# The prologue of an LSTM kernel: another way to the largest weight, and a first block summed without its scale

## The chip, the cores and the metric

One core of a Trainium2 chip. The metric is the device time in microseconds (us) of one execution; before the change it was 533.04 us, the median of three (532.89 to 533.62). TensorE is PE in the profile (its weight loads are PEld), VectorE is DVE, ScalarE is ACT, GpSimd is POOL, SyncE is SP.

## The reference

An LSTM over 256 steps and 8 sequences with hidden size 256, its hidden states added to `x`, and on the sum a modulated and demodulated dense layer, added again:

```
a = x_t @ Wx + b + h @ Wh                # (8, 1024): gates i, f, o, g
i, f, o = sigmoid(a[:, :768] in thirds); g = tanh(a[:, 768:])
c = f * c + i * g;  h = o * tanh(c)      # h starts as cond (8, 256), c as 0
x = x + all h
ys = cond / sqrt(256)
d  = rsqrt((ys * ys) @ (W1 * W1) + 1e-8)
out = x + ((x * ys) @ W1) * d
```

## The kernel before

Hidden units and gates lie on the partitions, 128 to a half (`h` or `k` is 0 or 1). Time goes in 16 blocks of 16 steps. For a block, the part of the gates that comes from `x` and the bias is summed by PE in PSUM for all 16 steps at once: gates i, f and g in one bank per half (`ifg_ps`), gate o of both halves in another (`o_ps`). `x` comes in rows, is transposed by PE (`turn_x`) and copied by ACT to `XT`. From the first step of a block on, PE works one such product for the next block in each step, beside the recurrence.

The recurrence (`recurrence`, L690) adds `h @ Wh` for one step into these banks: the state is split into two 16-bit parts `H_hi` and `H_lo`, the weights into `wh_hi` and `wh_lo`, and three products of parts are summed. So that the 16-bit parts lose nothing, the weights are multiplied by a power of two found from the largest absolute weight; ACT takes the factor out again (`unscale_reg`) as it works tanh on the gates. Sigmoids are worked by tanh, so gates i, f, o carry a factor one half. A step is a chain through three engines: PE products, ACT tanh (`tg`), DVE cell (`uv`, `tg`), ACT tanh (`tc`), DVE `H_hi`, and PE again. DVE's other work stands behind it in the step (`side`): the residual `R`, the modulated rows `Z`, the output.

Ahead of the loop lies the prologue. Each engine runs its own list of instructions in the order of the code, and semaphores tie them together:

- SP issues the loads of `Wh` (two halves), the bias, `Wx` (two halves) and `x` of block 1; ACT issues `cond`, `x` of block 0 and `W1`.
- PE sums `h0 @ Wh` into the banks of block 1 (`from_h0`, L736) with unscaled weights, and turns `x` of blocks 0 and 1.
- DVE takes the largest absolute weight of each partition (`row_max`, L342). POOL takes the maximum over the partitions by a library call (`partition_all_reduce`, L575). DVE then works the scale (L349 to L354), the 16-bit weights (L357, L369), half of the scaled `Wx` (L360, L361) and `h0_gates` (L365); ACT scales the other half of `Wx` (L298, L299).
- POOL splits the bias in three 16-bit parts (L586 to L592) behind its library call, and scales them (L594).
- PE sums block 0 from `XT` and scaled `Wx` (L622), and its bias (L631) once POOL has it. DVE adds `h0_gates` to the first step's column (L377, L514), ACT works tanh, and step 1 of the recurrence begins.

Of the kernel before, what the change touches and what calls it, by code (L numbers as in the profile page):

```python
# [12 lines left out]
P = 128  # L13
BT = 16
# [10 lines left out]
def lstm_modulated_residual(  # L25
# [30 lines left out]
    with ctx:  # L56
# [22 lines left out]
        bias_parts = sb("bias_parts", [3 * QUAD, P], BF16)  # L79
        bias_sel = sb("bias_sel", [3 * QUAD, ROWS, P], BF16)  # L80
        warm = sb("warm", [P, 512], BF16)
        ident = sb("ident", [P, P])

        row_max = sb("row_max", [P, KC])
        all_max = sb("all_max", [P, KC])
        top = sb("top", [P, 1])
        max_pow2 = sb("max_pow2", [P, 1])
# [3 lines left out]
        unscale = sb("unscale", [P, 1])  # L91

# [4 lines left out]
        first_gates = sb("first_gates", [P, KC, GATES, N])  # L97
        h0_gates = sb("h0_gates", [P, KC, GATES, N])
# [36 lines left out]

        h0_ps = ifg_ps[1]
# [14 lines left out]
        prep = sem("prep")  # L151
        max_ready = sem("max_ready")
        allmax_ready = sem("allmax_ready")
# [4 lines left out]
        h0_summed = sem("h0_summed")  # L158
        h0_scaled = sem("h0_scaled")
        first_summed = sem("first_summed")  # L160
        wx_scaled = [sem(f"wx_scaled{k}") for k in range(KC)]
        bias_ready = sem("bias_ready")
        scale_ready = sem("scale_ready")
        hi_ready = sem("hi_ready")
        g_hi_ready = sem("g_hi_ready")
        split_ready = sem("split_ready")
# [51 lines left out]
        def _(sp):  # L218
# [15 lines left out]
            load_x(1)  # L234
            for n in range(NB):
# [12 lines left out]
        def _(act):  # L248
            act.dma_start(cond_sb[:], cond).then_inc(cond_loaded, 16)
            act.dma_start(x_in[:, 0, :], x_rows[0:BT]).then_inc(x_loaded[0], 16)  # L250
            act.dma_start(w1_sb[:], W1.rearrange(w_view, p=P)).then_inc(w1_loaded, 16)

            def copy_xT(n, piece):

                w = KC * P // 4
                flat = XT[:, n % XT_BUFS].rearrange("p k t s -> p (k t s)")
                ins = nc.scalar.mul(flat[:, piece * w:(piece + 1) * w], xT_ps[:, piece * w:(piece + 1) * w], 2.0)
                if piece == 3:
                    ins.then_inc(XT_ready, 1)

            def side(n, s):
                if n == 1 and s == 3:
                    act.wait_ge(demod_turned, 1)
                    nc.scalar.copy(demod[:], y_ps[:, 0:D]).then_inc(demod_ready, 1)
# [8 lines left out]
            def step(n, s):  # L273
                t, q, r = n * BT + s, n % 2, s % 2
                for h in HALVES:
                    act.wait_ge(gates_ready[h], t + 1)
                    gates = first_gates[:, h, 0:3] if t == 0 else ifg_ps[q][h][:, 0:3, s, :]
                    nc.scalar.activation(tg[r][h][:, 0:3, :], gates, ACT.Tanh,  # L278
                                         scale=unscale_reg).then_inc(tg_ready[h], 1)
                act.wait_ge(o_summed, t + 1)  # L280
                gates = first_gates[:, :, 3] if t == 0 else o_ps[q][:, 0:KC, s, :]
                nc.scalar.activation(to[r][:], gates, ACT.Tanh, scale=unscale_reg)  # L282
# [10 lines left out]

            first_x(0)

            act.wait_ge(wx_loaded[0], 16)
            act.wait_ge(scale_ready, 1)
            nc.scalar.mul(wx_sb[:, 0, 0:IFO], wx_sb[:, 0, 0:IFO], scale_ifo[:]).then_inc(wx_scaled[0], 1)  # L298
            nc.scalar.mul(wx_sb[:, 0, IFO:G4], wx_sb[:, 0, IFO:G4], scale_g[:]).then_inc(wx_scaled[0], 1)  # L299

            nc.scalar.mul(wh_hi[:, :, IFO:G4], wh_sb[:, :, IFO:G4], scale_g[:]).then_inc(g_hi_ready, 1)
            first_x(1)
            act.wait_ge(w1_loaded, 16)
            nc.scalar.activation(w1_sq[:], w1_sb[:], ACT.Square).then_inc(w1_sq_ready, 1)

            unscale_reg = ctx.enter_context(act.register("unscale_reg"))
            nc.scalar.reg_load(unscale_reg, unscale[0:1, 0:1].bitcast(I32))
            for n in range(NB):
                for s in range(BT):
                    step(n, s)  # L310
# [3 lines left out]
        def _(dve):  # L314
            count = [0]

            def done(ins):

                count[0] += 1
                ins.then_inc(prep, 1)  # L320
                dve.wait_ge(prep, count[0])

            nc.vector.memset(warm[:], 0.0).then_inc(warm_set, 1)
            nc.vector.memset(bias_rows[:], 0.0).then_inc(bias_cleared, 1)
            nc.vector.memset(h0T[:].rearrange("p v k t s -> p (v k t s)"), 0.0).then_inc(h0_cleared, 1)
# [13 lines left out]
            for k in range(KC):  # L340
                dve.wait_ge(wh_loaded[k], 16)
                nc.vector.tensor_reduce(row_max[:, k:k + 1], wh_sb[:, k, :], AX.X, ALU.max,  # L342
                                        apply_absolute_value=True).then_inc(max_ready, 1)
            for k in range(KC):
# [3 lines left out]
            dve.wait_ge(allmax_ready, 1)  # L348
            done(nc.vector.tensor_reduce(top[:], all_max[:], AX.X, ALU.max))  # L349
            done(nc.vector.tensor_scalar(max_pow2[:].bitcast(I32), top[:].bitcast(I32), 0x7F800000, None, ALU.bitwise_and))  # L350
            done(nc.vector.tensor_scalar(unscale[:], max_pow2[:], 2.0 ** -30, 2.0 ** -14, ALU.max, ALU.mult))
            done(nc.vector.reciprocal(scale_w[:], unscale[:]))
            nc.vector.tensor_scalar(scale_ifo[:], scale_w[:], 0.25, None, ALU.mult)
            nc.vector.tensor_scalar(scale_g[:], scale_w[:], 0.5, None, ALU.mult).then_inc(scale_ready, 1)  # L354
            dve.wait_ge(scale_ready, 1)

            nc.vector.tensor_scalar(wh_hi[:, :, 0:IFO], wh_sb[:, :, 0:IFO], scale_ifo[:], None, ALU.mult).then_inc(hi_ready, 1)  # L357

            dve.wait_ge(wx_loaded[1], 16)
            nc.vector.tensor_scalar(wx_sb[:, 1, 0:IFO], wx_sb[:, 1, 0:IFO], scale_ifo[:], None, ALU.mult).then_inc(wx_scaled[1], 1)  # L360
            nc.vector.tensor_scalar(wx_sb[:, 1, IFO:G4], wx_sb[:, 1, IFO:G4], scale_g[:], None, ALU.mult).then_inc(wx_scaled[1], 1)  # L361

            dve.wait_ge(h0_summed, 1)
            for h in HALVES:
                nc.vector.tensor_scalar(h0_gates[:, h], h0_ps[h][:, :, 0, :], scale_w[:], None, ALU.mult).then_inc(h0_scaled, 1)  # L365
            dve.wait_ge(hi_ready, 1)
            dve.wait_ge(g_hi_ready, 1)
            for cols, scale in ((slice(0, IFO), scale_ifo), (slice(IFO, G4), scale_g)):
                nc.vector.scalar_tensor_tensor(out=wh_lo[:, :, cols], in0=wh_sb[:, :, cols], scalar=scale[:],  # L369
                                               in1=wh_hi[:, :, cols], op0=ALU.mult,  # L370
                                               op1=ALU.subtract).then_inc(split_ready, 1)

            dve.wait_ge(h0_scaled, 2)
            for h in HALVES:
                dve.wait_ge(first_summed, h + 1)
                nc.vector.tensor_tensor(first_gates[:, h, 0:3], h0_gates[:, h, 0:3], ifg_ps[0][h][:, 0:3, 0, :],  # L377
                                        ALU.add).then_inc(gates_ready[h], 1)
# [36 lines left out]
            def residual(m, k):  # L415
# [5 lines left out]
                nc.vector.tensor_tensor(R[:, k], rows(H_all[:, m % 2, k]), rows(XT[:, m % XT_BUFS, k]),  # L421
# [407 lines left out]
```

## Time and profile before

| what | value |
|---|---|
| median of three timed runs | 533.04 us |
| the profiled execution's own time | 531.76 us |
| its span, first to last instruction | 530.0 us |
| PE / DVE / ACT / POOL busy share of the span | 89% / 69% / 44% / 2% |
| mean granted TensorE clock | 0.986 of full |

The span is measured inside the execution; 1.76 us lie around it. The busy shares are means over a prologue and a loop with different limits: in the loop three engines hand one chain on, and in the prologue the engines wait for the loads and for each other. The line of 40 slices has one slice, the second (13.25 to 26.5 us), in which the granted clock is 0.5.

### The profile page before, as it was taken

What the parts mean: (1) busy time and instruction counts of PE and PEld (TensorE: products, weight loads), DVE (VectorE), ACT (ScalarE), POOL (GpSimd) and SP (SyncE); (2) the same over time, 40 slices, a digit from 0 to 9 for tenths busy, and PEclk for the clock granted to TensorE, in tenths of its full rate; (3) what the DMA queues carried; (4) which work ended last, traced back from release to release, by engine and by line L of the source; (5) the groups of instructions that cost most, each with busy time, mean ns of one, the idle gap of its engine ahead of it and who ended that gap; (6) DMA issues with size and microseconds to landing.
All of it is one profiled execution on the core that took longest, in us unless ns stands there. A gap on an engine that the chain in (4) does not pass through costs nothing.

```text
span 530.0 us, 30567 instructions
## 1 busy us (share of the span) xinstructions
PE 472.6 (89%) x13131; PEld 416.3 (79%) x13142; DVE 367.9 (69%) x2734; ACT 234.9 (44%) x1350; POOL 8.3 (2%) x21
## 2 busy tenths in 40 slices
PE   7488999999989999898999989899998989999885
PEld 4477887888878788887878878788887878888774
DVE  3467767777777777777677777767777676777765
ACT  1234444444444444444444444444444444444442
POOL 4100000000000000000000000000000000000000
PEclk9599999999999999999999999999999999999999
DMA  6000000000000000000000000000000000000000
GB/s 219 0 5 3 4 4 23 4 23 5 3 24 4 24 3 20 8 4 23 4 24 4 20 6 4 23 4 24 4 14 13 4 24 3 14 4 13 4 4 23
DMA packets 5656, 8.53 MB, mean 16 GB/s; under 512 B 624, under 2 KB 5008, under 8 KB 5520
## 3 DMA queue, kind: packets, MB, share of 16 engines
q1 hardware_dynamic: 5088, 6.18, 3.9%
q8 instruction: 103, 1.69, 1.3%
q10 hardware_dynamic: 432, 0.40, 0.3%
q14 instruction: 33, 0.27, 0.2%
HBM read 4.48 MB, written 2.10 MB: 12 GB/s over the span
## 4 chain that ended last, share of the span: by engine, by line
PE 58%; DVE 26%; issue 7%; ACT 7%; POOL 0%; POOLq 0%; DVEq 0%
PE ifg_ps L698 43%; DVE tg L388 11%; DVE uv L384 9%; ACT tg L278 6%; DVE H_hi L396 6%; PE o_ps L698 5%; PE ifg_ps L622 4%; PE y_ps L637 2%; PE o_ps L622 2%; PE o_ps L746 1%; PE turn_ps L603 1%; PE turn_ps L641 1%; DVE row_max L342 0%; PE ifg_ps L631 0%; PE y_ps L647 0%
## 5 line engine op out<-in xcount | busy, mean ns | idle before, releaser
L698 PE MATMUL ifg_ps<-H_hi,wh_hi 128*128 128x32 f16 x3060 | 195.4, 177 | 42.2 <-DVE H_hi L396 39.6
L698 PEld LDWEIGHTS ifg_ps<-H_hi,wh_hi 128*128 128x128 f16 x3060 | 147.3, 96 | 94.2 <-DVE H_hi L396 93.4
L278 ACT ACTIVATE tg<-ifg_ps 128x24 f32<-128x24 f32 x510 | 97.4, 191 | 222.4 <-PE ifg_ps L698 200.9
L698 PE MATMUL ifg_ps<-H_hi,wh_lo 128*128 128x32 f16 x3060 | 191.9, 176 | 0.0
L384 DVE SCALAR_TENSOR_TENSOR uv<-tg 128x16 f32<-128x16 f32 x512 | 87.8, 172 | 114.5 <-ACT tg L278 114.0
L698 PE MATMUL ifg_ps<-H_lo,wh_hi 128*128 128x32 f16 x3060 | 153.6, 176 | 0.0
L698 PEld LDWEIGHTS ifg_ps<-H_hi,wh_lo 128*128 128x128 f16 x3060 | 148.4, 96 | 0.0
L698 PEld LDWEIGHTS ifg_ps<-H_lo,wh_hi 128*128 128x128 f16 x3060 | 112.7, 96 | 0.0
L285 ACT ACTIVATE tc<-tg 128x8 f32<-128x8 f32 x512 | 104.6, 204 | 16.3
L622 PE MATMUL ifg_ps<-XT,wx_sb 128*128 128x128 f32 x384 | 90.2, 323 | 8.9 <-POOL bias_parts L594 4.5
L388 DVE SCALAR_TENSOR_TENSOR tg<-uv 128x8 f32<-128x8 f32 x512 | 85.4, 167 | 17.5
L396 DVE SCALAR_TENSOR_TENSOR H_hi<-to,tc 128x8 f16<-128x8 f32 x510 | 85.3, 167 | 8.2
L698 PE MATMUL o_ps<-H_hi,wh_lo 128*128 128x32 f16 x1020 | 89.5, 176 | 0.0
L698 PE MATMUL o_ps<-H_hi,wh_hi 128*128 128x32 f16 x1020 | 89.5, 176 | 0.0
L698 PE MATMUL o_ps<-H_lo,wh_hi 128*128 128x32 f16 x1020 | 89.5, 176 | 0.0
L402 DVE SCALAR_TENSOR_TENSOR H_all<-to,tc 128x8 f32<-128x8 f32 x512 | 81.3, 159 | 0.1
L409 DVE TENSOR_TENSOR H_lo<-H_all,H_hi 128x8 f16<-128x8 f32 x510 | 72.3, 163 | 0.0
L622 PEld LDWEIGHTS ifg_ps<-XT,wx_sb 128*128 128x128 f32 x384 | 59.1, 197 | 9.4 <-issue 4.7
L698 PEld LDWEIGHTS o_ps<-H_hi,wh_hi 128*128 128x128 f16 x1020 | 61.4, 96 | 0.0
L698 PEld LDWEIGHTS o_ps<-H_hi,wh_lo 128*128 128x128 f16 x1020 | 61.4, 96 | 0.0
L698 PEld LDWEIGHTS o_ps<-H_lo,wh_hi 128*128 128x128 f16 x1020 | 61.4, 96 | 0.0
L282 ACT ACTIVATE to<-o_ps 128x16 f32<-128x16 f32 x255 | 47.0, 184 | 27.8
(96 smaller groups left out, 250.3 us busy)
## 6 DMA issues: line engine op xcount, KB each, us to landing
out_dram<-o_sb SPq DMA_DIRECT2D x16, 128.0 KB, 2.3
x_in<-in_x_dram SPq DMA_DIRECT2D x15, 128.0 KB, 2.7
wh_sb<-in_L_cond_Wh_dram SPq DMA_DIRECT2D x2, 512.0 KB, 4.3
wx_sb<-in_L_cond_Wx_dram SPq DMA_DIRECT2D x2, 512.0 KB, 6.0
w_sb<-in_L_cond_weight_dram ACTq DMA_DIRECT2D x1, 256.0 KB, 6.6
x_in<-in_x_dram ACTq DMA_DIRECT2D x1, 128.0 KB, 5.3
bias_rows<-in_L_cond_b_dram SPq DMA_DIRECT2D x3, 4.0 KB
cond_sb<-in_cond_dram ACTq DMA_DIRECT2D x1, 8.0 KB
```

Source lines behind the costliest of these rows:

```text
L278: nc.scalar.activation(tg[r][h][:, 0:3, :], gates, ACT.Tanh, scale=unscale_reg).then_inc(tg_ready[h], 1)
L282: nc.scalar.activation(to[r][:], gates, ACT.Tanh, scale=unscale_reg)
L285: nc.scalar.activation(tc[r][h][:], tg[1 - r][h][:, 3, :], ACT.Tanh, scale=0.5).then_inc(tc_ready[h], 1)
L384: nc.vector.scalar_tensor_tensor(out=uv[r][h][:], in0=tg[r][h][:, 0:2, :], scalar=1.0, in1=tg[r][h][:, 2:4, :], op0=ALU.add, op1=ALU.mult) ...
L388: nc.vector.scalar_tensor_tensor(out=tg[1 - r][h][:, 3, :], in0=uv[r][h][:, 1, :], scalar=0.5, in1=uv[r][h][:, 0, :], op0=ALU.mult, op1=AL ...
L396: nc.vector.scalar_tensor_tensor(out=H_hi[h][:, w, w, :], in0=to[r][:, h, :], scalar=1.0, in1=tc[r][h][:], op0=ALU.add, op1=ALU.mult).then ...
L402: nc.vector.scalar_tensor_tensor(out=H_all[:, t // BT % 2, h, t % BT, :], in0=to[r][:, h, :], scalar=1.0, in1=tc[r][h][:], op0=ALU.add, op ...
L409: nc.vector.tensor_tensor(H_lo[h][:, w, w, :], H_all[:, t // BT % 2, h, t % BT, :], H_hi[h][:, w, w, :], ALU.subtract).then_inc(lo_made[h], 1)
L603: ins = nc.tensor.transpose(xT_ps[:, k * P:(k + 1) * P], x_in[:, n % 2, k * P:(k + 1) * P], ident[:])
L622: return nc.tensor.matmul(to.rearrange("p t s -> p (t s)"), wx_sb[:, k, cols], XT[:, n % XT_BUFS, k].rearrange("p t s -> p (t s)"), start= ...
L637: nc.tensor.matmul(y_ps[:, cols], Z[:, k], w1_sb[:, k, cols], start=(k == 0), stop=(k == KC - 1))
L698: ins = nc.tensor.matmul(to[:, window, :], w[:, k, cols], part[k][:, s % WIN], start=False, stop=True, skip_group_check=True)
```

## The change

It stays in the prologue, but for what the scale forces on the loop.

- The maximum over the partitions: DVE reduces the two halves to one column, PE transposes it into one row of PSUM, DVE reduces the row, and PE spreads the result over all partitions by a product with a row of ones.
- Block 0 is summed unscaled: `h0 @ Wh`, `x @ Wx` and the bias go into the same banks, with `XT` of block 0 times 0.5 and gate g's columns of `Wx` doubled by ACT. ACT works step 0's tanh without a factor and then multiplies steps 1 to 15 of each bank by the scale in place (`rescale`). `h0_gates` and `first_gates` are gone.
- From block 1 on the scale is in `XT` (`scale_x`), not in `Wx`. The residual takes it out again (`unscale_x`), so it becomes a three-operand instruction.
- The weights are split by half; the second half's lower part is worked inside step 0. The bias has an unscaled form and a scaled one, the latter by ACT.
- The load of `W1` moves from ACT's queue to SP's, behind `x` of block 1; its square and the four products with it move into steps 1 and 3.

```diff
+            for k in range(KC):
+                dve.wait_ge(wh_loaded[k], 16)
+                nc.vector.tensor_reduce(chunk_max[:, k:k + 1], wh_sb[:, k, :], AX.X, ALU.max,
+                                        apply_absolute_value=True).then_inc(chunk_max_ready, 1)
+            dve.wait_ge(chunk_max_ready, KC)
+            nc.vector.tensor_reduce(row_max[:], chunk_max[:], AX.X, ALU.max).then_inc(row_max_ready, 1)
+            dve.wait_ge(max_turned, 1)
+            nc.vector.tensor_reduce(top[:], max_row_ps, AX.X, ALU.max).then_inc(top_ready, 1)
...
-            pool.wait_ge(max_ready, KC)
-            nc.gpsimd.partition_all_reduce(all_max[:], row_max[:], P, bass.bass_isa.ReduceOp.max).then_inc(allmax_ready, 1)
...
-            pool.wait_ge(scale_ready, 1)
-            nc.gpsimd.tensor_scalar(bias_parts[:], bias_parts[:], scale_w[0:3 * QUAD, :], None, ALU.mult).then_inc(bias_ready, 1)
+            nc.gpsimd.tensor_copy(bias_parts[third, :], bias_rest[third, :]).then_inc(bias_ready, 1)
...
+            def rescale(bank, gates, ready):
+                late = bank[:, 0:gates, 1:BT, :].rearrange("p g t s -> p g (t s)")
+                nc.scalar.mul(late, late, scale_w[:]).then_inc(ready, 1)
...
+            for h in HALVES:
+                act.wait_ge(first_summed[h], 1)
+                nc.scalar.activation(tg[0][h][:, 0:3, :], ifg_ps[0][h][:, 0:3, 0, :], ACT.Tanh).then_inc(tg_ready[h], 1)
+                rescale(ifg_ps[0][h], 3, rescaled[h])
+                if h == 0:
+                    first_x(1)
...
+                if t == 0:
+                    split_lo(1, g_cols, scale_g)
                 side(n, s)
...
-                nc.vector.tensor_tensor(R[:, k], rows(H_all[:, m % 2, k]), rows(XT[:, m % XT_BUFS, k]),
-                                        ALU.add).then_inc(R_ready, 1)
+                nc.vector.scalar_tensor_tensor(out=R[:, k], in0=rows(XT[:, m % XT_BUFS, k]),
+                                               scalar=4.0 if m == 0 else unscale_x[:], in1=rows(H_all[:, m % 2, k]),
+                                               op0=ALU.mult, op1=ALU.add).then_inc(R_ready, 1)
...
+                if first:
+                    pe.wait_ge(hi_ready[1], 1)
+                    pe.wait_ge(lo_ready[1], 2)
                 pe.wait_ge(hi_made[1], t)
```

On VectorE, in the prologue from the squares of `ys` on, the list before was this (`ys_rep` is the modulation spread over the block's steps):

```order
L338 TENSOR_TENSOR ys_sq<-ys 128x16 [waits ys_ready]
L342 TENSOR_REDUCE row_max<-wh_sb 128x1 [waits wh_loaded0]
L342 TENSOR_REDUCE row_max<-wh_sb 128x1 [waits wh_loaded1]
L345 TENSOR_SCALAR ys_rep<-ys 128x128 x2
L349 TENSOR_REDUCE top<-all_max 128x1 [waits allmax_ready]
L350 TENSOR_SCALAR max_pow<-top 128x1 [waits prep]
L351 TENSOR_SCALAR unscale<-max_pow 128x1 [waits prep]
```

and now it is this:

```order
L358 TENSOR_TENSOR ys_sq<-ys 128x16 [waits ys_ready]
L361 TENSOR_SCALAR ys_rep<-ys 128x128 x2
L365 TENSOR_REDUCE chunk_max<-wh_sb 128x1 [waits wh_loaded0]
L365 TENSOR_REDUCE chunk_max<-wh_sb 128x1 [waits wh_loaded1]
L368 TENSOR_REDUCE row_max<-chunk_max 128x1 [waits chunk_max_ready]
L370 TENSOR_REDUCE top<-y_ps 1x1 [waits max_turned]
L372 TENSOR_SCALAR max_pow<-top 1x1 [waits top_ready]
L375 TENSOR_SCALAR unscale<-y_ps 128x1 [waits max_spread]
```

The two `ys_rep` have moved ahead of the reduces, and the waits for POOL have become two waits for PE.

```order
L571 AFFINE_SELECT bias_sel<-bias_sel 96x256 [waits sel_ready] x2
L575 ISA
L575 ISA all_max<-row_max 128x2 [waits max_ready]
L586 CAST bias_parts<-bias_rows 96x128 [waits b_loaded]
L587 ISA
L587 TENSOR_TENSOR bias_rest<-bias_rows,bias_parts 96x128 [waits pool_prep]
```

and now it is this:

```order
L595 AFFINE_SELECT bias_sel<-bias_sel 96x768 [waits sel_ready] x2
L595 AFFINE_SELECT bias_sel<-bias_sel 96x256
L595 AFFINE_SELECT bias_sel<-bias_sel 96x256 [waits sel_ready] x2
L608 CAST bias_parts<-bias_rows 96x128 [waits b_loaded]
L609 TENSOR_TENSOR bias_rest<-bias_rows,bias_parts 96x128 [waits pool_prep]
```

The call is gone, and with it both settings of the library behind the first select.

On TensorE, from the second half of `h0 @ Wh` to the first products of step 1, it was:

```order
L739 MATMUL ifg_ps<-h0T,wh_sb 128x128 [waits wh_loaded1]
L739 MATMUL ifg_ps<-h0T,wh_sb 128x128 x7
L603 MATMUL turn_ps<-ident,x_in 128x128 [waits x_loaded1,XT_ready]
...
L622 MATMUL ifg_ps<-XT,wx_sb 128x128 [waits bias_ready,sel_ready,wx_scaled1]
L622 MATMUL ifg_ps<-XT,wx_sb 128x128 x2
L631 MATMUL ifg_ps<-bias_sel,bias_parts 128x128 x3
...
L622 MATMUL ifg_ps<-XT,wx_sb 128x128 [waits XT_ready,h0_scaled]
L698 MATMUL ifg_ps<-H_hi,wh_hi 128x32 [waits hi_made0,split_ready]
```

and now it is:

```order
L798 MATMUL y_ps<-ident,row_max 1x128 [waits row_max_ready]
L772 MATMUL ifg_ps<-h0T,wh_sb 128x128 [waits wh_loaded1]
L772 MATMUL ifg_ps<-h0T,wh_sb 128x128 x2
L804 MATMUL y_ps<-max_pow,ones 128x1 [waits ones_ready,max_pow2_ready]
...
L642 MATMUL ifg_ps<-XT,wx_sb 128x128 [waits wx_loaded0,sel_ready,XT_ready]
...
L652 MATMUL ifg_ps<-bias_sel,bias_parts 128x128 [waits bias_ready]
...
L722 MATMUL ifg_ps<-H_hi,wh_hi 128x32 [waits rescaled0,lo_ready0,hi_made0,g_hi_ready,hi_ready0]
...
L722 MATMUL ifg_ps<-H_hi,wh_hi 128x32 [waits hi_made1,lo_ready1,hi_ready1]
```

The transposed maximum and its spreading stand inside the products of `h0`, the products of block 0 wait for the loads and no longer for the scale, and the weights' split is waited for at step 1, its second half only in front of the third group of products.

## Rows read from the trace of the kernel before

**Rows 1.** The page's chain that ended last, shares by engine.

```profile
PE 58%; DVE 26%; issue 7%; ACT 7%; POOL 0%; POOLq 0%; DVEq 0%
```

**Rows 2.** Chain of the first 40 us: start us, us, engine, tile, line.

```profile
5.67 2.27 DVE row_max L342 x2
7.94 5.03 issue
...
13.63 7.25 issue
20.88 0.43 POOL bias_rest L587
...
22.87 0.70 POOLq L56
...
23.70 1.62 PE ifg_ps L622 x6
25.32 0.32 PE ifg_ps L631 x3
...
28.34 0.22 ACT to L282
...
28.99 1.05 PE ifg_ps L698 x36
```

**Rows 3.** Stretches: length, busy us of PE, PEld, DVE, ACT, POOL; clock; DMA.

```profile
10.00:14.00 4.00, 0.46 (x3) 0.20 (x2) 0.52 (x4) 0.00 (x0) 0.59 (x2) 0.98 0.17 53
14.00:24.00 10.00, 4.08 (x17) 3.82 (x18) 4.92 (x10) 2.91 (x8) 2.31 (x6) 0.50 0.00 0
24.00:28.00 4.00, 4.00 (x25) 3.86 (x25) 0.64 (x4) 0.45 (x2) 0.00 (x0) 0.56 0.00 0
28.00:60.00 32.00, 28.10 (x814) 24.98 (x813) 22.56 (x177) 14.55 (x83) 0.00 (x0) 1.00 0.02 4
```

**Rows 4.** POOL's instructions in time: start us, us, instruction, [idle before].

```profile
2.77 4.33 POOL L571 TENSOR_SCALAR_AFFINE_SELECT bias_sel<-bias_sel 96x768 bf16<-96x768 bf16 x6
...
13.22 0.33 POOL L586 CAST bias_parts<-bias_rows 96x128 bf16<-96x128 f32 x1
```

**Rows 5.** DVE's instructions in time, first 30 us.

```profile
4.94 0.73 DVE L338 TENSOR_TENSOR ys_sq<-ys 128x16 f32<-128x16 f32 x1
...
7.85 0.35 DVE L345 TENSOR_SCALAR ys_rep<-ys 128x128 f32<-128x128 f32 x2
13.37 0.16 DVE L349 TENSOR_REDUCE top<-all_max 128x1 f32<-128x2 f32 x1 [5.18 <-POOL all_max L575]
...
14.21 0.14 DVE L354 TENSOR_SCALAR scale_g<-scale_w 128x1 f32<-128x1 f32 x1
14.39 1.02 DVE L357 TENSOR_SCALAR wh_hi<-wh_sb,scale_ifo 128x1536 f16<-128x1536 f32 x1
...
16.51 1.82 DVE L369 SCALAR_TENSOR_TENSOR wh_lo<-wh_sb,scale_ifo,wh_hi 128x1536 f16<-128x1536 f32 x1
18.25 0.74 DVE L369 SCALAR_TENSOR_TENSOR wh_lo<-wh_sb,scale_g,wh_hi 128x512 f16<-128x512 f32 x1
...
29.02 0.28 DVE L409 TENSOR_TENSOR H_lo<-H_all,H_hi 128x8 f16<-128x8 f32 x2
```

**Rows 6.** PE's instructions in time; a 32-bit product has two records.

```profile
8.10 1.95 PE L739 MATMUL ifg_ps<-h0T,wh_sb 128*128 128x128 f32 x16
10.57 0.41 PE L603 MATMUL turn_ps<-ident,x_in 128*128 128x128 f32 x2 [0.52 <-DMA x_in<-in_x_dram]
```

**Rows 7.** Groups of instructions: count | busy us, mean ns | idle before.

```profile
L421 DVE TENSOR_TENSOR R<-H_all,XT 128x128 f32<-128x128 f32 x30 | 8.8, 292 | 0.3 <-issue 0.3
...
L461 DVE TENSOR_TENSOR root_sq<-root 128x16 f32<-128x16 f32 x4 | 0.7, 168 | 0.0
...
L299 ACT ACTIVATE wx_sb<-wx_sb,scale_g 128x256 f32<-128x256 f32 x1 | 0.5, 492 | 0.0
...
L264 ACT COPY demod<-y_ps 128x256 f32<-128x256 f32 x1 | 0.4, 354 | 0.0
```

More of the change, by code:

```diff
@@ L82, in lstm_modulated_residual @@
         ident = sb("ident", [P, P])
[L84 to L87, printed above, removed]
+        ones = sb("ones", [1, P])
+        chunk_max = sb("chunk_max", [P, KC])
+        row_max = sb("row_max", [P, 1])
+        top = sb("top", [1, 1])
+        max_pow2 = sb("max_pow2", [1, 1])
         scale_w = sb("scale_w", [P, 1])
@@ L261, in side @@
             def side(n, s):
+                if n == 0 and s == 1:
+                    act.wait_ge(w1_loaded, 16)
+                    nc.scalar.activation(w1_sq[:], w1_sb[:], ACT.Square).then_inc(w1_sq_ready, 1)
                 if n == 1 and s == 3:
@@ L308, in _ @@
+            nc.scalar.activation(to[0][:], o_ps[0][:, 0:KC, 0, :], ACT.Tanh)
+            for h in HALVES:
+                act.wait_ge(c_ready[h], 1)
+                nc.scalar.activation(tc[0][h][:], tg[1][h][:, 3, :], ACT.Tanh, scale=0.5).then_inc(tc_ready[h], 1)
+            rescale(o_ps[0], KC, o_rescaled)
             for n in range(NB):
                 for s in range(BT):
-                    step(n, s)
+                    if n > 0 or s > 0:
+                        step(n, s)
         @block.vector
@@ L349, in _ @@
[L349 to L352, printed above, removed]
+            for k in range(KC):
+                dve.wait_ge(wh_loaded[k], 16)
+                nc.vector.tensor_reduce(chunk_max[:, k:k + 1], wh_sb[:, k, :], AX.X, ALU.max,
+                                        apply_absolute_value=True).then_inc(chunk_max_ready, 1)
@@ L363, in _ @@
[L363 to L366, printed above, removed]
-            dve.wait_ge(g_hi_ready, 1)
[L368 to L371, printed above, removed]
@@ L374, in _, with split_hi, split_lo @@
[L374 to L378, printed above, removed]
+            def split_hi(k):
+                nc.vector.tensor_scalar(wh_hi[:, k, 0:IFO], wh_sb[:, k, 0:IFO], scale_ifo[:], None, ALU.mult).then_inc(hi_ready[k], 1)
+            def split_lo(k, cols, scale):
+                nc.vector.scalar_tensor_tensor(out=wh_lo[:, k, cols], in0=wh_sb[:, k, cols], scalar=scale[:],
+                                               in1=wh_hi[:, k, cols], op0=ALU.mult,
+                                               op1=ALU.subtract).then_inc(lo_ready[k], 1)
@@ L380, in cell @@
+            ifo_cols, g_cols = slice(0, IFO), slice(IFO, G4)
+            for k in range(KC):
+                split_hi(k)
+            dve.wait_ge(hi_ready[0], 1)
+            split_lo(0, ifo_cols, scale_ifo)
+            dve.wait_ge(g_hi_ready, 1)
+            split_lo(0, g_cols, scale_g)
+            dve.wait_ge(c0_ready, 3 * KC)
             def cell(t, h):
@@ L785, in _ @@
-            pe.wait_ge(h0_scaled, 2)
+            pe.wait_ge(wh_loaded[0], 16)
+            for h in HALVES:
+                for gate in range(GATES):
+                    from_h0(h, gate, 0)
+            turn_x(0)
+            pe.wait_ge(row_max_ready, 1)
+            nc.tensor.transpose(max_row_ps, row_max[:], ident[:]).then_inc(max_turned, 1)
+            pe.wait_ge(wh_loaded[1], 16)
+            for gate in range(3):
+                from_h0(0, gate, 1)
+            pe.wait_ge(max_pow2_ready, 1)
@@ new lines, in _ @@
+            pe.wait_ge(ones_ready, 1)
+            nc.tensor.matmul(max_all_ps, ones[:], max_pow2[:], start=True, stop=True).then_inc(max_spread, 1)
+            from_h0(0, 3, 1)
+            for gate in range(GATES):
+                from_h0(1, gate, 1)
+            pe.wait_ge(XT_ready, 1)
+            pe.wait_ge(sel_ready, 6)
+            for h in HALVES:
+                for gate in range(3):
+                    for k in range(KC):
+                        if h == 0 and gate == 0:
+                            pe.wait_ge(wx_loaded[k], 16)
+                        if h == 0 and gate == 2:
+                            pe.wait_ge(wx_doubled[k], 1)
+                        gates_from_x(0, (GATES * h + gate) * KC + k)
+                if h == 0:
+                    pe.wait_ge(bias_ready, 1)
+                for gate in range(3):
+                    ins = gates_from_bias(0, GATES * h + gate)
+                ins.then_inc(first_summed[h], 1)
+                if h == 0:
+                    turn_x(1)
@@ L786, in _ @@
+            for h in HALVES:
+                for k in range(KC):
+                    gates_from_x(0, (GATES * h + 3) * KC + k)
+            for h in HALVES:
+                ins = gates_from_bias(0, GATES * h + 3)
+            ins.then_inc(first_o_summed, 1)
             for n in range(NB):
```

159 lines of the change are left out of this document (77 added, 82 removed).

## The prediction

> **What bounds the kernel now.** I read the chain that ended last first. Over the whole span it is PE, DVE and ACT in turn [rows 1]: the recurrence, which the change leaves as it is. So I read the chain of the first 40 us, up to the first product of step 1 at 28.99 us [rows 2]. There nobody computes for long: of its time from 7.94 us on, 5.03 and 7.25 us are marked "issue", on POOL. The first ends with the library call for the maximum, the second with POOL's next subtraction. After the second come 1.99 us of POOL's bias work (20.88 to 22.87), then the scaling of the bias, and only then, at 23.70 us, PE goes on with block 0, at once and with nothing else missing: from there to step 1 another 5.29 us pass.
>
> The third view is the table of stretches [rows 3]. From 10 to 14 us PE was busy for 0.46 us, and from then on its granted clock was 0.50, the lower level (1.2 of 2.4 GHz), until near the end of the stretch from 24 to 28 us, which has a mean of 0.56; PE had been at work since 23.70 us. So the idle time before cost twice: the last part of the prologue also ran at half clock. A 32-bit product has two records; 16 records in 1.95 us at the full clock (the last 0.28 is its own way out) start 0.112 us apart, 0.22 us a product [rows 6]; three products in 1.62 us were 0.54 each, at the lower [rows 2].
>
> **The change, part by part.** I work out when step 1 starts, from the moment R at which the largest weight of each partition stands.
>
> R. The two reduces run 5.67 to 7.94 us now [rows 2]. Behind them comes a reduce of two columns, like `top` with 0.16 us [rows 5], and 0.03 us to hand over. The pair `ys_rep` now goes first: 0.35 us, of which about 0.28 lengthens the list [rows 5]. That gives 8.4 us, the lower end. But the pair moves into POOL's six selects, which run from 2.77 to 7.10 us [rows 4]. There `ys_sq` took 0.73 us [rows 5], where the same operation and shape took 168 ns in the loop [rows 7]: 0.56 us lost. If the pair stood until the last select ended, it would end at 7.45 us, the reduces at 9.72 and R would be 9.9, the upper end. I take one more loss of the size seen, R = 9.0. The Trainium skill (SBUF — State Buffer, "Who interferes with whom") says that DVE and GpSimd share one pair of ports, and that whoever comes second stands for the whole instruction of the other. By that rule `ys_rep` can stand behind one select or two, which is R between 8.8 and 9.5; the row of `ys_sq` agrees with it.
>
> PE from R. In its list stand: the hand-over (0.13 us, as between `H_hi` and the products of step 1), the transpose (0.11), three products of `h0` (0.67), the one-column product (0.11), five more of `h0` (1.12), six of block 0 (1.34), three of the bias (0.107 each at the lower clock [rows 2], so 0.16 here). That is 3.64 us; with 0.2 for the way out, ACT can begin half 0 at R+3.85. Then the two transposes of block 1 (0.22), six products and a bias (1.50): half 1 at R+5.55. Then gate o, four products and two of the bias (1.00): R+6.55. The maximum's way through DVE (about 0.3 for a row of 128, 0.15 for the mask, 0.28 for the transpose ahead of it) ends at about R+0.95, just where PE arrives at its one-column product; I add 0.1 for that wait, which holds up the rest of PE's list, so gate o is there at R+6.65.
>
> What hides beside it. The bias on POOL now follows the selects: a cast (0.33) [rows 4] and 1.99 us [rows 2], ready at about 9.4 us, wanted at 12.5. `Wx` is loaded ahead of `x` of block 1 on the same queue, and that had landed by 10.57 us [rows 6]; wanted at 11.1, and `W1` no longer runs beside it. DVE: scale from R+1.3 to R+2.0 (`top` to `scale_g` took 0.98 before [rows 5]), the high parts 1.1 us (1.02 in one piece), the first half of the low parts 1.5 us (1.82 for 1536 columns and 0.74 for 512 give 1.01 for 768 and 0.48 for 256) [rows 5]. It is free at R+4.5, 0.4 us after half 0's tanh; the first cell takes 0.4, `wh_lo` of half 1 1.01, and half 1's cell is done at R+6.3, ahead of gate o's tanh. If all this cover were gone, DVE would be the bound with 0.3 us more.
>
> ACT: `rescale` of 360 columns in PSUM shows in no row. From 256 columns out of PSUM (354 ns) and 256 columns of SBUF with a scale per partition (492 ns, times 360/256) [rows 7], it is between 0.35 and 0.7 us; I take 0.5, nearer the PSUM row. Between the tanh of half 0 (R+4.1) and that of half 1 (R+5.65) it has 1.5 us for one rescale and the four copies of block 1 (0.54 together), and 0.75 for the second rescale ahead of gate o. At the upper end it is late by 0.15 us.
>
> Step 1. From gate o's tanh to the first product passed 0.65 us (28.34 to 28.99) [rows 2]: R+7.3, 16.3 us. A new wait follows: the third group of products needs `wh_lo` of half 1, whose last 256 columns stand on DVE behind both `H_lo`. These ended 0.96 us after the tanh began (29.30 against 28.34) [rows 2, 5], plus 0.48 is R+8.1; the third group would have started 0.31 us into the step, at R+7.6. PE, with all of step 1 queued behind it, stands for 0.5 us (0.2 to 0.7). Step 1 thus begins as if at 16.8 us, not 28.99: 12.2 us gone.
>
> The loop. Copies of `XT` with a scale per partition and the residual with a third operand lie in slack: DVE and ACT work them after their part of a step, before PE's next result. The residual took 292 ns as a plain sum [rows 7]; the 1.01 for 768 columns and 0.48 for 256 above make 0.34 us of it, 0.05 more. Only its last instance, after step 255, stands on the path: 0.05. The square of `W1` and the four products merely change steps. Eight added waits of PE at step 1, 0.1 us in all. Nothing else stays.
>
> **Sum.** 531.76 (the profiled execution, 530.0 span) less 12.2, plus 0.15, is 519.7 us. That execution lies 1.28 us below the median of the runs, 533.04; at the median it is 521.0 us, which I predict. With R = 8.4 and a stall of 0.2 the profiled sum is 518.8; with R = 9.9, a late rescale (0.15), DVE late (0.3) and a stall of 0.7 it is 521.3, at the median 522.5. Own range 518.8 to 522.8.
>
> **Rivals.** *The clock falls all the same.* PE still has holes: before R, before the one-column product, at step 1. Were the granted clock at the lower level from R to step 1, 24 products of R's list at 0.54 instead of 0.22 us (7.7) and the eight of the bias twice as long (0.4) add 8.1 us: 529.1. Against it: before, it fell after a stretch with 0.46 of 4 us busy [rows 3]; now PE's longest hole from 7 us on is about 0.7 us (8.3 to R, and around gate o's tanh). 8%.
>
> *The bias stays late.* The 7.25 us stand in front of POOL's first subtraction, and it is not shown that the library call made them. If they stay, behind a cast that ends at 7.43 us, the bias is ready at 14.7 + 2.0 = 16.7 us, where PE wants it at 12.5: 4.2 us later, 525.2; and PE would stand as it did when the clock fell. For it: the gap lies behind a cast, not behind the call. Against it: in the list before, an instruction that sets POOL's library stood in front of the call and another in front of that subtraction, and both gaps lie at these; in the new list neither stands. The Trainium skill (GPSIMD Engine Reference, section on dispatch) says that the first call of a freshly loaded library pays about 6 us with no instruction to be seen; both gaps agree with it in size (5.03 and 7.25), and by that rule both go when nothing is loaded. 6%.
>
> *Slower: the recurrence starts at the lower clock and stays there.* Step 1's 36 products took 1.05 us at the full clock [rows 2]; at the lower they would take about twice that, 1.05 us more a step on the path. From 12 steps on the gain is eaten; a whole first block (15 steps) would give 521.0 + 15.8 = 536.8 us. For it: the loop now begins without the 5 us of dense 32-bit work in which the clock had come back. Against it: from 28 to 60 us PE is busy for 28.1 of 32 us, and the clock held at 1.00 [rows 3]. 3%.
>
> **How the numbers follow.** The forecast has 81%, the clock 8, the late bias 6, the slow loop 3, and 2 are left for a gain eaten just so. The range holds the forecast's own and reaches toward the two middle rivals: 518.5 to 524.8 us. A measurement of this kernel tells about 0.2% (1.07 us) from no change; the first three cases are faster by more: 0.95 faster, 0.02 the same, 0.03 slower.
>
> **What would show it.** The chain of the new prologue without POOL; `row_max` of 2 columns ending near 9.0 us, and `ys_rep` longer than 212 ns each; the first H_hi product at 16.3 us (15.7 to 17.2) with a gap of 0.5 us before the third group, ended by DVE's `wh_lo`; a granted clock of 1.00 from 7 us on; the loop's steps as long as before. It is wrong if POOL's bias ends after 12.5 us, if the clock falls below 1.00 between 10 and 20 us, or if 28.99 minus the new start is not what the time loses.

## The result, and the profile after

The changed kernel takes 520.4 us, the median of four runs (519.28 to 520.96), against 533.0 us (532.89 to 533.62): a ratio of 0.9759, with a 95% interval of 0.9739 to 0.9779. Timed again beside the experiments it gave 0.9766 [0.9734, 0.9797] and 0.9749 [0.9725, 0.9774]. Its profiled execution took 519.28 us, with a span of 517.5 us: 12.5 us less than before on either scale. The median of the kernel before was between 531.88 and 533.54 us from one group of runs to the next, so runs are compared by their ratios, or within a group.

The page's chain that ended last, after; [rows 1] is its row of before:

```profile
PE 60%; DVE 27%; ACT 7%; issue 5%; DVEq 0%
```

POOL has left the chain. The chain of the first 40 us (start us, us, engine, tile, line), which answers to [rows 2]:

```profile
5.42 0.48 DVE ys_rep L361 x2
5.90 2.26 DVE chunk_max L365 x2
8.40 0.27 PE y_ps L798
8.67 0.67 PE ifg_ps L772 x6
9.34 0.31 PE y_ps L804 x2
9.65 0.42 PE o_ps L772 x2
...
14.20 0.95 PE o_ps L642 x8
15.30 0.18 ACT to L329
...
15.93 0.45 PE ifg_ps L722 x12
16.38 0.33 issue
16.71 0.49 PE ifg_ps L722 x13
```

The two long pieces marked "issue" are gone. From 8.40 us to the tanh of gate o at 15.30 nearly all of the chain is PE's own list. Step 1 begins at 15.93 us instead of 28.99, and it is interrupted once, ahead of its third group of products: due 0.31 us into the step, at 16.24, this starts at 16.71, 0.47 us late. In the next steps the trace is as before.

The stretches of [rows 3] (length, busy us of PE, PEld, DVE, ACT, POOL; granted clock; DMA):

```profile
10.00:14.00 4.00, 4.00 (x41) 3.98 (x40) 3.93 (x12) 2.79 (x9) 0.00 (x0) 1.00 0.09 28
14.00:24.00 10.00, 8.77 (x223) 8.13 (x221) 5.56 (x42) 4.84 (x24) 0.00 (x0) 1.00 0.06 17
24.00:28.00 4.00, 3.49 (x104) 3.11 (x102) 2.87 (x24) 1.79 (x11) 0.00 (x0) 1.00 0.03 6
```

In the first of them PE was busy for 0.46 us before and is busy throughout now; the granted clock is 1.00, the upper level, in all three.

POOL's bias work in time, as in [rows 4], and DVE's list from `row_max` on, as in [rows 5]:

```profile
7.16 0.29 POOL L608 CAST bias_parts<-bias_rows 96x128 bf16<-96x128 f32 x1 [0.24 <-DMA bias_rows<-in_L_cond_b_dram]
7.53 0.42 POOL L609 TENSOR_TENSOR bias_rest<-bias_rows,bias_parts 96x128 f32<-96x128 f32 x1
...
9.20 0.28 POOL L614 CAST bias_parts<-bias_rest 32x128 bf16<-32x128 f32 x1
```

```profile
8.19 0.15 DVE L368 TENSOR_REDUCE row_max<-chunk_max 128x1 f32<-128x2 f32 x1
8.71 0.28 DVE L370 TENSOR_REDUCE top<-y_ps 1x1 f32<-1x128 f32 x1 [0.36 <-PE y_ps L798]
...
16.13 0.48 DVE L389 SCALAR_TENSOR_TENSOR wh_lo<-wh_sb,scale_g,wh_hi 128x256 f16<-128x256 f32 x1
```

The subtraction follows the cast at once where 7.25 us lay between them, and the bias is ready at 9.48 us. The last lower part of the weights ends at 16.61 us, 0.1 before PE's third group.

The operations that no row of before showed (count | busy us, mean ns | idle before), beside [rows 7]:

```profile
L443 DVE SCALAR_TENSOR_TENSOR R<-XT,unscale_x,H_all 128x128 f32<-128x128 f32 x28 | 9.9, 352 | 0.3 <-issue 0.3
...
L267 ACT ACTIVATE XT<-turn_ps,scale_x 128x64 f32<-128x64 f32 x60 | 15.0, 303 | 0.0
...
L308 ACT ACTIVATE ifg_ps<-ifg_ps,scale_w 128x360 f32<-128x360 f32 x2 | 1.1, 532 | 0.0
...
L308 ACT ACTIVATE o_ps<-o_ps,scale_w 128x240 f32<-128x240 f32 x1 | 0.4, 425 | 0.0
```

### The profile page after: what moved, and what is told of

Same layout as the page of the kernel before. It is cut to its first block, busy times and chain, and to the rows that moved or that the text cites. A ratio compares the mean times of both kernels' runs of the same rounds, so it can differ in the third digit from the quotient of the medians.

```text
span 517.5 us, 30580 instructions
## 1 busy us (share of the span) xinstructions
PE 470.6 (91%) x13145; PEld 413.0 (80%) x13145; DVE 369.0 (71%) x2734; ACT 241.1 (47%) x1354; POOL 7.4 (1%) x19
## 3 DMA queue, kind: packets, MB, share of 16 engines
q8 instruction: 103, 1.69, 1.4%
## 4 chain that ended last, share of the span: by engine, by line
PE 60%; DVE 27%; ACT 7%; issue 5%; DVEq 0%
PE ifg_ps L722 44%; DVE tg L410 11%; DVE uv L406 9%; ACT tg L291 7%; DVE H_hi L418 6%; PE o_ps L722 5%; PE ifg_ps L642 4%; PE y_ps L658 2%; PE o_ps L642 2%; PE turn_ps L623 1%; PE o_ps L779 1%; PE turn_ps L662 1%; DVE chunk_max L365 0%; PE ifg_ps L652 0%; PE ifg_ps L772 0%
## 5 line engine op out<-in xcount | busy, mean ns | idle before, releaser
L297 ACT ACTIVATE tc<-tg 128x8 f32<-128x8 f32 x510 | 104.2, 204 | 16.3
L642 PE MATMUL ifg_ps<-XT,wx_sb 128*128 128x128 f32 x384 | 87.1, 313 | 0.0
L642 PEld LDWEIGHTS ifg_ps<-XT,wx_sb 128*128 128x128 f32 x384 | 56.5, 189 | 0.0
```

Of the source, the lines that this page charges most:

```text
L297: nc.scalar.activation(tc[r][h][:], tg[1 - r][h][:, 3, :], ACT.Tanh, scale=0.5).then_inc(tc_ready[h], 1)
L642: return nc.tensor.matmul(to.rearrange("p t s -> p (t s)"), wx_sb[:, k, cols], XT[:, n % XT_BUFS, k].rearrange("p t s -> p (t s)"), start= ...
```

## The experiments

Three questions were left. Do the two long gaps on POOL come from the library call (theory A), or does the second belong to the subtraction behind it (theory B)? What is each part of the change worth? And what is left in the new prologue?

**The bias ahead of the call.** The kernel before, with the bias split first and scaled by ACT:

```diff
-            nc.gpsimd.partition_all_reduce(all_max[:], row_max[:], P, bass.bass_isa.ReduceOp.max)
...
             nc.gpsimd.tensor_copy(bias_parts[third, :], bias_rest[third, :])
+            nc.gpsimd.partition_all_reduce(all_max[:], row_max[:], P, bass.bass_isa.ReduceOp.max)
...
-            nc.gpsimd.tensor_scalar(bias_parts[:], bias_parts[:], scale_w[0:3 * QUAD, :], None, ALU.mult)
+            nc.scalar.mul(bias_parts[:], bias_parts[:], scale_w[0:3 * QUAD, :])
```

> The kernel before, with the bias split ahead of POOL's library call and the bias scaled by ACT, so that no POOL instruction follows the call. Theory A (the 7.25 us in front of the first subtraction are the library being set back after the call): the split ends near 9.5 us, the gap of about 5 us moves behind it and the call comes at 15.0 to 15.5, the scale near 16.5 instead of 14.35 us, the bias no longer bounds, step 1 begins at 24.5 to 26.6 us instead of 28.99: 528.6 to 530.7 us. Theory B (the gap belongs to POOL's first subtraction, whatever stands ahead): the gap stays at 7.4 to 14.7 us, the split ends near 16.7, the call comes near 22, and the kernel is about 6 us slower, 539 us.

It took 538.69 us against 533.2, a ratio of 1.0097 [1.0078, 1.0116]: 1% slower, and clear of the spread. POOL's instructions in time:

```profile
11.26 0.28 POOL L563 TENSOR_SCALAR_AFFINE_SELECT ident<-ident 128x128 f32<-128x128 f32 x1 [10.34 <-issue]
...
17.32 0.42 POOL L588 TENSOR_TENSOR bias_rest<-bias_rows,bias_parts 96x128 f32<-96x128 f32 x1
...
25.11 0.37 POOL L596 PARTITION_ALL_REDUCE all_max<-row_max  x1 [5.85 <-issue]
```

The time is where B put it, the reason is not. The subtraction runs without a gap, so B's mechanism falls; but POOL stands for 10.34 us at the very start of the execution, ahead of its first select, where the kernel before has no such gap. Only memsets precede that select. A new theory: the call's library stays on POOL when the execution ends, and the next execution pays for setting it back. In the kernel before, the subtraction behind the call does that.

**The same, with the library set back at the end.** One subtraction that nobody waits for stands behind the call:

```diff
             nc.gpsimd.partition_all_reduce(all_max[:], row_max[:], P, bass.bass_isa.ReduceOp.max)
+            pool.wait_ge(allmax_ready, 1)
+            nc.gpsimd.tensor_tensor(bias_rest[:], bias_rows[:], bias_rows[:], ALU.subtract)
```

> As x1 (the kernel before, bias split ahead of the library call), and behind the call a subtraction on POOL that nobody waits for, so that POOL ends the program with the library it begins with. Theory A (the engine keeps its library from one execution to the next, and x1 paid 10.3 us at its start for the one that the call had left): the first select comes near 1.4 us again, the call at 15.0 to 15.5 us, step 1 at 24.5 to 26.6 us: 528.6 to 530.7 us. Theory B (x1's late start has another cause, such as the longer program): the first select stays at 11 us and the time at 538.7 us.

528.03 us against 531.88, a ratio of 0.9931 [0.9913, 0.995]. POOL again:

```profile
1.42 0.29 POOL L563 TENSOR_SCALAR_AFFINE_SELECT ident<-ident 128x128 f32<-128x128 f32 x1 [0.50 <-POOL ident L561]
...
15.20 0.37 POOL L596 PARTITION_ALL_REDUCE all_max<-row_max  x1 [5.70 <-issue]
22.28 0.39 POOL L598 TENSOR_TENSOR bias_rest<-bias_rows 96x128 f32<-96x128 f32 x1 [6.71 <-issue]
```

The late start is gone, and the gap of 6.71 us now lies ahead of a subtraction that nobody needs. Both gaps thus come with the call. That the one loads its library and the other sets POOL back is read from the instructions without tiles that stand at these two places in the list of before. Step 1 starts at 24.83 us, 4.16 earlier than before; the medians say 3.85 us. This is what taking the bias out from behind the call is worth by itself.

**The changed kernel with the call put back,** behind the bias:

```diff
-            nc.tensor.transpose(max_row_ps, row_max[:], ident[:])
-            nc.vector.tensor_reduce(top[:], max_row_ps, AX.X, ALU.max)
-            nc.tensor.matmul(max_all_ps, ones[:], max_pow2[:], start=True, stop=True)
+            nc.gpsimd.partition_all_reduce(all_max[:], row_max[:], P, bass.bass_isa.ReduceOp.max)
```

> The changed kernel with one part undone: the maximum over the partitions is POOL's library call again, behind the bias split. Theory A (both POOL gaps counted, the second more): the bias stays early (about 9.5 us), the call comes at 14.8 to 15.4 us, the scale near 16.3 instead of 10.35; step 0 is summed as early as in the changed kernel, but its rescaling, the weights' split and with them step 1 wait for the scale: step 1 as if at 21 to 22.5 us instead of 16.4, 525 to 526.6 us, and up to 2 more if TensorE's idle time costs the clock. Theory B (the bias alone bounded the prologue, and the new way to the maximum bought nothing): 520.4 us, as the changed kernel.

535.26 us against 533.2, a ratio of 1.0044 [1.0027, 1.0061]; its first select waits 10.42 us. This miss has the reason just found. With the same subtraction behind the call:

> As x3 (the changed kernel with the library call for the maximum), with the same subtraction behind the call that sets the library back. Theory A (two library loads on the way cost as such, of which the one for the call is about 5 us): the call at 15.0 to 15.5 us, the scale near 16.3, step 1 as if at 21 to 22.5 us; TensorE idles from about 13 to 21 us, so the first steps are at the lower clock, at the 0.1 us a step that x3 showed: 525 to 527.5 us. Theory B (the maximum's way was free beside the bias): 520.4 us.

525.52 us against 531.88, a ratio of 0.9877 [0.9854, 0.99]. Its chain where step 1 begins:

```profile
20.63 0.48 PE ifg_ps L726 x12
21.11 0.51 issue
21.63 0.80 PE ifg_ps L726 x24
```

Step 1 begins at 20.63 us; with the new way to the maximum it begins at 15.93. That is 4.70 us, and the spans differ by 5.8 (523.3 and 517.5): with the call, PE waits ahead of step 1, and its granted clock is 0.50 from 17 to 27 us, which fits the rest; no run has the one without the other.

The parts, in this order: bias out from behind the call, 0.0069 of some 533 us, 3.7; unscaled block 0 and the scale in `x`, with all else but the new way to the maximum, 2.9 (0.9931 to 0.9877); the maximum on PE and DVE, 5.9 (0.9877 to 0.9766). They sum to 12.5 because each begins where the other ends; by the intervals of the ratios the first is known to 1 us, the others to about 2. In another order the shares would differ, since each uncovers the next.

**The clock of the old prologue.** The kernel before, with 18 and 26 warm-up products of 512 columns in PE's two idle stretches:

```diff
                 turn_x(1)
+                warm_up(18, o_ps[1])
...
+                warm_up(26, o_ps[1])
                 pe.wait_ge(wx_scaled[1], 2)
```

> The kernel before, with 18 and 26 more warm-up products of 512 columns on TensorE in its two idle stretches of the prologue, into a bank not yet used. Theory A (the idle stretches cost the clock, and with it part of the 5.29 us from 23.70 us to step 1): the granted clock stays at 1.00 from 7 us on, the bias still comes near 23.6 us, and step 1 begins 2.0 to 2.9 us earlier, near 26.5 us: 530.1 to 531.0 us. Theory B (the clock plays no part in the prologue's length): 533 us. If the fillers themselves are late they show in front of the first product after the bias.

530.79 us against 533.2, a ratio of 0.9955 [0.9941, 0.9969]. Its stretch from 10 to 14 us, and two pieces of its chain:

```profile
10.00:14.00 4.00, 2.99 (x14) 1.54 (x16) 0.28 (x2) 0.00 (x0) 0.59 (x2) 1.00 0.14 38
```

```profile
23.73 0.91 PE ifg_ps L622 x6
...
27.22 1.05 PE ifg_ps L698 x36
```

With PE busy the clock stays at the upper level, and from the bias to step 1 pass 3.49 us instead of 5.29 [rows 2]: 1.8 us in the trace, 2.4 by the medians. The idle time before the bias did cost twice, as the prediction says. This gain is not a fourth part: whatever ends the idle time brings it along.

**What is left at step 1.** The stall ahead of the third group, and `ys_rep` ahead of the reduces. First, the last lower part of the weights behind the second cell of step 0, ahead of both `H_hi`, where it stood behind both `H_lo`; second, `ys_rep` in steps 2 and 3; third, both:

```diff
+                if t == 0:
+                    split_lo(1, g_cols, scale_g)
...
-                if t == 0:
-                    split_lo(1, g_cols, scale_g)
                 side(n, s)
```

```diff
                 if n == 0:
+                    if 2 <= s < 2 + KC:
+                        nc.vector.tensor_scalar(ys_rep[:, s - 2], ...)
```

> The changed kernel with the last 256 columns of wh_lo worked behind the second cell of step 0, in DVE's idle time ahead of H_hi (0.77 us of which it needs 0.48), instead of behind H_lo. Theory A (these columns alone end PE's stall in step 1): the gap before the third group of products goes, 0.45 us less than the changed kernel in the profile, 517.0 us of span. Theory B (another wait stands right behind it, H_hi of half 1 or the sequencer's waits): the gap stays within 0.1 us.

> The changed kernel with the two ys_rep moved from ahead of the reduces into steps 2 and 3. Theory A (they delay the maximum, and PE's list hangs on it from there): the reduces start 0.5 us earlier, PE takes the transpose at 8.0 us instead of 8.4, and step 1 begins 0.35 to 0.4 us earlier: 517.1 us of span. Theory B (the load of the second half of Wx, at 10.55 us, bounds the list behind): no change, and PE waits before its first products of block 0.

> x4 and x5 in one. If their gains are on one chain and add: 0.8 to 0.85 us less span than the changed kernel, 516.7 us. If x5's gain is taken back by the load of Wx: as x4, 517.0.

Beside a fresh run of the changed kernel (519.36 us, 0.9766 [0.9734, 0.9797]): 518.64 (0.9747 [0.9721, 0.9773]), 518.87 (0.9749 [0.9723, 0.9776]) and 518.29 us (0.9742 [0.9714, 0.977]). The chains at step 1, of the first, the second and both:

```profile
15.92 0.79 PE ifg_ps L722 x25
```

```profile
15.45 0.45 PE ifg_ps L723 x12
15.90 0.33 issue
16.23 0.49 PE ifg_ps L723 x13
```

```profile
15.45 0.79 PE ifg_ps L723 x25
...
17.37 0.81 PE ifg_ps L723 x25
```

The first has no stall, and its next step begins at 17.85 us instead of 18.33. The second moves the whole list from R on 0.48 us forward, and keeps the stall. Both together put the next step at 17.37, 0.96 us earlier: the two add up. The intervals of the ratios overlap; the places in the traces and the spans (517.5 against 516.8, 516.9 and 516.4) tell them apart. Both together are 0.96 us ahead of the changed kernel in the traces; of the 1.07 us between the medians a part may be the lower clock of two of the changed kernel's five executions.

**The changed kernel again.** It was timed unchanged, to see its spread:

> The changed kernel once more, beside x4 to x6 on the same chip. 519.3 to 521.0 us. If the two levels seen (spans of 517.5 and 519.1 us) come from the granted clock, the executions with a mean clock near 0.99 are the longer ones; if they come from elsewhere, span and clock do not go together.

This execution (518.8 us of span) was profiled at a lower clock in the first steps of the loop. Two of its stretches:

```profile
18.00:20.00 2.00, 1.74 (x51) 1.67 (x50) 1.32 (x11) 1.39 (x7) 0.00 (x0) 0.72 0.01 4
20.00:24.00 4.00, 4.00 (x62) 3.69 (x62) 2.04 (x17) 1.15 (x7) 0.00 (x0) 0.50 0.02 4
```

Its chain there, and the same places of the profile after:

```profile
18.33 1.10 PE ifg_ps L722 x36
...
20.37 1.10 PE ifg_ps L722 x36
...
21.79 1.69 PE y_ps L668 x8
23.48 0.63 PE ifg_ps L642 x2
...
28.04 0.82 PE ifg_ps L722 x25
```

```profile
20.27 1.06 PE ifg_ps L722 x36
...
21.64 0.89 PE y_ps L668 x8
22.52 0.32 PE ifg_ps L642 x2
...
26.55 0.80 PE ifg_ps L722 x25
```

Up to 18.33 us the two agree. Then the clock falls to the lower level, and the step that begins at 26.55 begins at 28.04: 1.49 us, of which the 32-bit products of `W1` take 0.80. Of 14 executions of the changed kernel five have a mean clock of 0.988 or 0.989 and a span of 518.8 to 519.9 us; the other nine have 517.3 to 518.1. Of the five only this one was traced.

Does the fall come from PE's holes at step 1? The two holes, ahead of the first and of the third group, were filled, each with one product of 512 columns whose result nobody reads; then the kernel with both edits had the first hole filled; and the changed kernel ran beside them:

```diff
                     gates_from_x(n + 1, s)
+                    if n == 0 and s == 0:
+                        warm_up(1, o_ps[1])
...
                     if first:
+                        warm_up(1, o_ps[1])
                     pe.wait_ge(hi_ready[1], 1)
```

> The changed kernel with one warm-up product of 512 columns (0.21 us at the full clock) in each of TensorE's two holes at step 1, ahead of the first and of the third group, in a bank not yet used; nothing waits for them. The changed kernel's executions lie on two levels, 4 of 9 so far with a mean clock of 0.988 to 0.989 and 1.3 to 2.4 us longer; in the one with a trace the clock fell at 18.9 us for 10 us. Theory A (the holes around step 1 let the clock fall): all or nearly all executions at 0.996 or more, spans of 517.3 to 517.7 us, with the gaps as long as before. Theory B (the fall has nothing to do with these holes): again two or three of five near 0.989, with spans of 518.8 or more.

> x6 (wh_lo's last columns and ys_rep moved out of the chain) with one warm-up product ahead of step 1's first group, the only hole left there. If the filler costs nothing and the hole still matters: spans of 516.3 to 516.5 us in all executions, 518.1 to 518.4 us, the fastest of all kernels. If the filler is late it shows as a later first group, up to 0.2 us.

> The changed kernel unchanged, a third time, beside x7 and x8 on the same chip. Two levels again if the fall of the clock is a matter of the execution: some near 0.989 with spans of 518.8 us or more, the others at 0.997 to 1.0 with 517.3 to 517.7 us.

519.91 us (0.9746 [0.9724, 0.9769]), 518.96 us (0.9726 [0.9704, 0.9749]) and 519.92 us (0.9749 [0.9725, 0.9774]). With the holes filled none of five executions has the low mean, without them one of five on the same chip; but the second edit above keeps its hole and has none in five either, and the profiles of both kernels with the two edits, filled or not, still show a shorter fall, and so does that of the changed kernel beside them (0.50 from 24 to 26 us, at a mean of 0.996). Five executions of a kernel are too few. Counted over the changed kernel, its three edits above and the two fillings, a low mean stands in none of 20 executions of the four kernels in which the hole ahead of the third group is gone or filled, and in five of 19 of the two that keep it. That points at this hole, but it was counted after the fact, and the shorter falls speak against it: what makes the clock fall there stays open, and filling the holes brought nothing that the times show.

## Why the prediction was right, and where it was not

521.0 us was predicted, with a range of 518.5 to 524.8; 520.4 was measured.

**The two gaps.** The prediction took both as the library's, with 6% for the rival that the second stays. The split of the bias follows its cast at once, and the two pairs of runs with and without a subtraction behind the call show that the call makes both. The Trainium skill (GPSIMD Engine Reference, "Instruction dispatch") says that the first call of a freshly loaded library pays about 6 us without an instruction to be seen. The trace agrees: 5.70 to 5.93 us in the four kernels with a call behind the bias. The prediction read this size into both gaps, and that holds for the first alone: the second is longer (7.25 us before, 6.71 and 6.93 in the two runs), and stands behind the call and not in front of it.

**R was mis-sized.** Predicted 9.0 us, between 8.4 and 9.9; `row_max` ended at 8.34, just under the lower end. The term that failed is the loss of 0.56 us to POOL's selects. The select beside `ys_sq` in the kernel before, and what ran there after:

```profile
4.78 0.86 POOL L571 TENSOR_SCALAR_AFFINE_SELECT bias_sel<-bias_sel 96x768 bf16<-96x768 bf16 x1
```

```profile
4.53 0.86 POOL L595 TENSOR_SCALAR_AFFINE_SELECT bias_sel<-bias_sel 96x768 bf16<-96x768 bf16 x1
4.96 0.47 DVE L358 TENSOR_TENSOR ys_sq<-ys 128x16 f32<-128x16 f32 x1
5.34 0.21 DVE L361 TENSOR_SCALAR ys_rep<-ys 128x128 f32<-128x128 f32 x1
5.35 0.47 POOL L595 TENSOR_SCALAR_AFFINE_SELECT bias_sel<-bias_sel 96x256 bf16<-96x256 bf16 x1
5.48 0.42 DVE L361 TENSOR_SCALAR ys_rep<-ys 128x128 f32<-128x128 f32 x1
```

`ys_sq` starts while a select runs, and ends with it: at 5.67 us before [rows 5], where the select ends at 5.64, and at 5.43 now, where it ends at 5.39. The selects run 0.25 us earlier now, so it takes 0.47 us instead of 0.73. The first `ys_rep` starts just ahead of a select and takes the 0.21 us that it takes away from them. The second starts inside it and ends at 5.90, the select at 5.82: it takes 0.42. So the loss is what is left of the one select that is met. `ys_rep` lost 0.21 us by it and `ys_sq` won 0.26, which turns the lower end of 8.4 into 8.35; the prediction took the old loss once more.

The kernel with the bias ahead of the call shows both sides: its selects come 10 us later, `ys_sq` meets none and takes 0.17 us, and the second `ys_rep` meets a long one near its start and takes 0.88. The Trainium skill (SBUF — State Buffer, "Who interferes with whom") gives the shared ports to whoever issues first, for the whole instruction, while the other is blocked. The trace agrees, with `ys_sq` and `ys_rep` held until 0.03 to 0.08 us after the select. The Trainium skill says this there of instructions with two inputs beside one that reads, as `ys_sq`, and of DVE's two-port modes; which mode `ys_rep` ran in, no trace here shows. The 8.8 to 9.5 us that the prediction drew from that rule are too high, since the trace shows the rest of one short select and not one or two whole ones.

**PE's list was a little longer than worked out.** From R to the tanh of gate o 6.96 us passed instead of 6.65, to the first product of step 1 7.59 instead of 7.3. The product that spreads the maximum was put at 0.11 us with a wait of 0.1; it has 0.31, and the two records behind it 0.42 instead of 0.22. So R 0.66 too late and the list 0.3 too short make 15.93 instead of 16.3.

**The new wait** was sized right: 0.47 us late against 0.5, behind the instruction named (`wh_lo` of half 1, 0.48 us), and its removal gave 0.48 us back. The 0.1 us put down for eight added waits of PE shows nowhere. Step 1 goes on as if begun at 16.40, against 16.8 predicted. That is 12.59 us gone instead of 12.2, and the span shows 12.5: the loop's steps kept their length, and the tail lost 0.06 us by the longer residual (predicted 0.05).

**What hides.** `rescale` took 0.53 us for 360 columns and 0.42 for 240 (predicted 0.35 to 0.7, taken 0.5). The bias was ready at 9.48 us (9.4 predicted, wanted at 12.30). The residual with its third operand takes 352 ns (0.34 predicted), the copies of `XT` 303 ns; both lie in slack, since the span keeps what step 1 gained.

**The clock** was 1.00 from 10 to 28 us in the profile after, as forecast. But the profile after is one of the nine. In five executions of 14 the mean is lower, and in the one of them that was traced the clock falls at the start of the loop, where the forecast left it at 1.00; the price of the five is 1.4 to 2.6 us of span against the median of the others of the same group. The "slower" rival names that place, and missed the price: it doubled the 36 products of a step, 1.05 us, where they take 1.10 instead of 1.06 and a step 2.04 instead of 1.94. At 0.1 us a step the gain would last for some 125 steps, not 12, and the fall traced above lasts for about five.

That the median came within 0.6 us is in part luck. The profiled sum was 0.4 us too long (519.7 against 519.28), because R stood 0.66 us too late and the list was 0.3 us too short: two errors that partly cancel. From there the prediction added 1.28 us, the distance between the profiled execution and the median in the kernel before. It came out as 1.12, but because two of the four executions have the lower mean clock, which no term of the sum holds.

## What to carry to other kernels

The wait marked "issue" on GpSimd in front of a library call was time of the call here, and so was the next one behind it; look what waits behind both, and whether the call is the last thing of its engine, since then the next execution pays. Where a chain of waits is taken apart piece by piece, count the clock with it: after the first two parts PE was still idle and its granted clock still fell (0.62 and 0.64 from 14 to 24 us), and only the third kept it busy up to the loop. When work moves from in front of the loop into it, look for the first step's wait on it: here one instruction in DVE's list was worth 0.48 us. And where DVE and GpSimd work side by side, look at which instruction meets which, one by one: a mean over the pair (318 ns) hides that one took 213 and the other 422.

## What the runs showed of the hardware

- **What the call leaves on POOL outlives the execution.** A call left as POOL's last work costs 10.34 and 10.42 us at the start of the next one; a subtraction behind it brings that to 0.50 us, as in the kernel before, and takes its own 6.71 and 6.93 us beside other work.
- **Loading doesn't wait for the call's operands.** In the kernel before the selects end at 7.10 us [rows 4] and the operand is there only at 7.92, but the gap that the chain shows from 7.94 ends at 12.97 [rows 2]: 5.87 us from the last select, as long as the 5.70 to 5.93 us of the runs in which the operand had long stood.
- **The lower clock does not weigh alike on all products.** The recurrence's 36 products of 16 bits and 32 columns take 1.10 us instead of 1.06, two records of a 32-bit product of 128 columns 0.61 to 0.63 instead of 0.32, and the eight of `W1` 1.69 instead of 0.89.
- **Some DVE instructions that start inside a select of POOL end with it, others run through.** `ys_sq` and the second `ys_rep` ended 0.03 to 0.08 us after the select that they met and took from 0.42 to 0.88 us, by what was left of it; with none beside them they take 0.17 and 0.21. `h0T`, read from PSUM, starts in the same select of the kernel after at 4.79 us and is through at 5.03, and of the two reduces of the kernel before the one wholly beside selects takes 1.20 us like the other.
